# Combining the expert results: two of the four loads in halves, another order, and one batch summed on GpSimd

## The diff under test

Six loads instead of four, in the order batch 0 (k = 0), batch 0 (k = 1), batch 3 whole, batch 1 whole, batch 2 (k = 0), batch 2 (k = 1). A half reads 2 KB from each partition's 4 KB, and has a semaphore of its own, so that the first add of batches 0 and 2 waits for its half alone. GpSimd does both adds of batch 3, VectorE the six others. The stores are issued in the order batch 0, 1, 3, 2. All loads and stores remain in SyncE's one queue.

```diff
--- before.py
+++ after.py
@@ -226,8 +226,8 @@
         gu_full, silu_done, hid_done = sem("gu_full"), sem("silu_done"), sem("hid_done")
         dn_full, yo_done = sem("dn_full"), sem("yo_done")
         y_sent = [sem(f"y_sent{j}") for j in range(XRING)]
-        ld_y = [sem(f"ld_y{n}") for n in range(NB)]
-        add_step = sem("add_step")
+        ld_y = [[sem(f"ld_y{n}_{k}") for k in range(TOPK)] for n in range(NB)]
+        add_step, pool_add = sem("add_step"), sem("pool_add")
         stored = sem("stored")
 
         block = ctx.enter_context(nc.Block())
@@ -411,10 +411,17 @@
 
             for j in range(XRING):
                 sp.wait_ge(y_sent[j], len(range(j, RUN, XRING)) * 16)
-            for n in range(NB):
-                sp.dma_start(y_back[:, n, :, :].rearrange("p k c -> p (k c)"), ys_view[n, :, :]).then_inc(ld_y[n], 16)
-            for n in range(NB):
-                sp.wait_ge(add_step, 2 * (n + 1))
+            for n in (0, NB - 1, *range(1, NB - 1)):
+                if n in (0, NB - 2):
+                    for k in range(TOPK):
+                        sp.dma_start(y_back[:, n, k, :], ys_view[n, :, POS * k:POS * (k + 1)]).then_inc(ld_y[n][k], 16)
+                else:
+                    sp.dma_start(y_back[:, n, :, :].rearrange("p k c -> p (k c)"), ys_view[n, :, :]).then_inc(ld_y[n][0], 16)
+            for n in (0, 1, NB - 1, *range(2, NB - 1)):
+                if n == NB - 1:
+                    sp.wait_ge(pool_add, TOPK)
+                else:
+                    sp.wait_ge(add_step, TOPK * (n + 1))
                 sp.dma_start(out_view[n, :, :, :], X[:, TPB * n:TPB * (n + 1), :]).then_inc(stored, 16)
             sp.wait_ge(stored, 16 * NB)
 
@@ -563,6 +570,12 @@
                     in_=yo[:, s % XRING, :], in_offset=None, bounds_check=NO_DEST - 1, oob_is_err=False).then_inc(y_sent[s % XRING], 16)
 
             pipeline(pool, [(2, send)], beside={3: [lambda t=t: scatter(NB - 1, t) for t in range(TPB)]})
+            part = X[:, TPB * (NB - 1):TPB * NB, :].rearrange("p t c -> p (t c)")
+            pool.wait_ge(ld_y[NB - 1][0], 16)
+            for k in range(TOPK):
+                if k:
+                    pool.wait_ge(pool_add, k)
+                g.tensor_tensor(part, part, y_back[:, NB - 1, k, :], ALU.add).then_inc(pool_add, 1)
 
 
         @block.scalar
@@ -1025,13 +1038,14 @@
                 3: part[5:7],
                 4: [part[7], lambda: table_steps(EARLY, LATE, 0, 8)],
                 5: [lambda: table_steps(EARLY, LATE, 8, 16)]})
-            for n in range(NB):
-                dve.wait_ge(ld_y[n], 16)
+            for n in range(NB - 1):
                 part = X[:, TPB * n:TPB * (n + 1), :].rearrange("p t c -> p (t c)")
                 for k in range(TOPK):
+                    if k == 0 or n in (0, NB - 2):
+                        dve.wait_ge(ld_y[n][k], 16)
+                    if k:
+                        dve.wait_ge(add_step, TOPK * n + k)
                     v.tensor_tensor(part, part, y_back[:, n, k, :], ALU.add).then_inc(add_step, 1)
-                    if k == 0:
-                        dve.wait_ge(add_step, 2 * n + 1)
 
 
         @block.tensor
```

## The computation

```python
x = x + attn(_layernorm(x))             # Toeplitz mixer, 8 heads
x = x + xattn(_layernorm(x), ctx_1024)  # 16 heads
x = x + ffn(_layernorm(x))

def ffn(x):                             # per token, E = 8, K = 2
    routing = softmax(xf @ router_w.T)
    top_w, top_i = lax.top_k(routing, K)
    top_w = top_w / jnp.sum(top_w, axis=-1, keepdims=True)
    combine = combine.at[jnp.arange(N)[:, None], top_i].add(top_w)
    h = silu(einsum('nd,ehd->neh', xf, w_gate)) * einsum('nd,ehd->neh', xf, w_up)
    y = einsum('neh,edh->ned', h, w_down)
    return einsum('ned,ne->nd', y, combine)
```

## Baseline

| what | value |
|---|---|
| median of 3 runs | 286.03 us (285.32 to 287.15) |
| the profiled execution: its time, its span | 287.1 us, 285.4 us |
| busy share of the span: PE, DVE, ACT, POOL | 88%, 67%, 57%, 43% |
| first y_back load issued | 273.67 us |
| DVE busy, 277 to 283 us | 5.27 us of 6 |
| DMA share and rate, 276 to 281 us, for each us | 1.00 to 1.06, 342 to 430 GB/s |
| POOL busy, 274 to 285.4 us | 0.00 us |

### One profiled run, no edit

How to read it: one execution, slowest core, us unless ns; L and a number is a source line. 1 busy time by engine, 2 the same in 40 slices (tenths; PEclk the granted TensorE clock), 3 DMA queues, 4 the chain that set the end, 5 groups by cost and what they waited for, 6 DMA issues and landing times.

```text
span 285.4 us, 5730 instructions
## 1 busy us (share of the span) xinstructions
PE 250.8 (88%) x1700; PEld 215.0 (75%) x1700; DVE 190.0 (67%) x713; ACT 162.8 (57%) x343; POOL 124.1 (43%) x183
## 2 busy tenths in 40 slices
PE   6999998989989999999999999983897979999700
PEld 2758675676779999889988989872786979999600
DVE  5677748569659888998898889898275222222216
ACT  1666465464668777767776777660254646665400
POOL 7438899741101000106510650073137777776610
PEclk9999999999999999999999999999599999999955
DMA  6999999910004000001100110016776759984157
GB/s 178 320 229 203 199 202 200 200 19 0 2 1 149 0 0 3 1 0 40 37 3 0 40 39 3 0 47 183 203 214 201 215 149 291 336 262 121 42 175 266
DMA packets 38446, 34.05 MB, mean 119 GB/s; under 512 B 3581, under 2 KB 31234, under 8 KB 38288
## 3 DMA queue, kind: packets, MB, share of 16 engines
q1 hardware_dynamic: 34384, 28.50, 41.9%
q0 software_dynamic: 2272, 4.24, 4.2%
q10 hardware_dynamic: 1760, 0.94, 1.2%
HBM read 19.80 MB, written 14.32 MB: 120 GB/s over the span
## 4 chain that ended last, share of the span: by engine, by line
PE 53%; DVE 22%; issue 8%; DMA 7%; POOL 6%; SPq 2%; ACT 1%; DVEq 0%; POOLq 0%
PE num L1177 11%; DVE X L918 9%; PE bank L1252 7%; PE bank L1138 5%; PE num L1116 4%; POOL expert_out L561 4%; PE num L1262 3%; PE bank L245 3%; PE bank L246 3%; PE bank L247 3%; PE bank L1080 3%; PE num L245 2%; PE num L247 2%; PE num L246 2%; POOL dispatched L541 2%
## 5 line engine op out<-in xcount | busy, mean ns | idle before, releaser
L918 DVE SCALAR_TENSOR_TENSOR X<-num,rden,X 128x128 f32<-128x128 f32 x256 | 72.0, 343 | 6.6
L1177 PEld LDWEIGHTS num<-kvw_sb,q 128*128 128x128 f32 x512 | 66.4, 190 | 8.6 <-ACT q L580 2.6
L1177 PE MATMUL num<-kvw_sb,q 128*128 128x130 f32 x512 | 68.1, 276 | 2.1 <-DVE X L918 2.1
L541 POOL DMA_INDIRECT dispatched<-rows,slot_i x32 | 31.3, 977 | 52.5 <-DVE rows L984 44.0
L561 POOL DMA_INDIRECT expert_out<-yo,xb x39 | 38.1, 976 | 21.1 <-issue 11.0
L663 ACT ACTIVATE relu_z<-bank 128x512 f32<-128x512 f32 x64 | 38.0, 594 | 15.5 <-PE bank L247 15.4
L580 ACT ACTIVATE q<-relu_z 128x512 f32<-128x512 f32 x64 | 40.4, 632 | 6.7 <-DVE acc L837 0.8
L1018 DVE TENSOR_TENSOR hid<-bank,silu_g 128x256 f32<-128x256 f32 x39 | 16.4, 423 | 41.8 <-ACT silu_g L688 41.8
L1252 PE MATMUL bank<-xT,wgu_sb 128*128 128x128 f32 x312 | 43.2, 284 | 0.2 <-ACT xT L580 0.2
L1252 PEld LDWEIGHTS bank<-xT,wgu_sb 128*128 128x128 f32 x312 | 39.6, 199 | 0.5 <-issue 0.5
L245 PE MATMUL bank<-y2T_hi,feat_hi 128*128 128x512 f32 x64 | 30.3, 474 | 0.1
(11 more groups left out here) (170 smaller groups left out, 401.7 us busy)
## 6 DMA issues: line engine op xcount, KB each, us to landing
wgu_sb<-in_wgu SPq DMA_DIRECT2D x39, 256.0 KB, 3.7
dispatched<-pad_row SPq DMA_DIRECT2D x3, 2795.0 KB, 32.6
xb<-dispatched SPq DMA_DIRECT2D x39, 65.0 KB, 3.1
y_back<-expert_out SPq DMA_DIRECT2D x4, 512.0 KB, 4.9
wd_sb<-in_wd SPq DMA_DIRECT2D x1, 1024.0 KB, 4.8
out<-X SPq DMA_DIRECT2D x4, 256.0 KB, 2.4
X<-in_x SPq DMA_DIRECT2D x3, 256.0 KB, 6.4
expert_out<-yo,xb POOLq DMA_INDIRECT x39, 3.4
```

The costliest lines, as they stand in the source:

```text
L541: g.indirect_dma_start(out=xs, out_offset=bass.IndirectOffsetOnAxis(ap=slot_i[:, t, k:k + 1], axis=0), in_=rows[:, k, t, :], in_offset=Non ...
L918: v.scalar_tensor_tensor(tile_of(n, t), banks[:, t // 2, t % 2, 0:P], rden[:, h % 2, t:t + 1], tile_of(n, t), ALU.mult, ALU.add).then_inc( ...
L1177: nc.tensor.matmul(num[:, 2 * (h % 2) + t // 2, HA * (t % 2):HA * (t % 2 + 1)], q[:, h % 4, part], kvw_h, start=True, stop=True).then_inc( ...
```

## A guess before measuring

The prediction took VectorE's adds in the tail as the limit, by only a little over the transfers. A saving of 0.05 to 0.1 us and up to 0.2 us for bunched stores cancel, giving 286.0 us (285.0 to 287.1).

## On the chip

New time over old: 1.011, so slower.

| | kernel before | changed kernel |
|---|---|---|
| median (10 runs each) | 286.92 us (285.32 to 287.58) | 290.17 us (287.81 to 290.87) |
| the profiled execution: its time, its span | 287.1 us, 285.4 us | 289.73 us, 287.9 us |

The ratio is 1.011, interval 1.0081 to 1.0138: the change makes the kernel slower by 3 us. The forecast of 286.0 us (285.0 to 287.1) missed. 0.9 us of the distance lies in the base: the forecast started from the median of three runs of the kernel before (286.03 us), and ten runs have 286.92 us.

A forecast was written before the change was run, and what follows sets the result against it.

The forecast's parts named there:

- The step on sharing: In the tail, GpSimd's adds take about 1.3 us each beside VectorE's, which keep their 0.69 us.
- the sum: In the tail, batch 1 lands near 279.8, then four VectorE adds of 0.69 us end at 282.6, against 282.65.
- The strongest slow way named: In the tail, GpSimd's adds take 2.6 us each, delaying the last store: 287.2 us; slower by over 1%: chance 0.02.
- path of the forecast: In the tail, VectorE's adds end at 282.6 and GpSimd's two at 281.2, in time for the last store near 282.7.
- The term of the transfers: In the tail's loads, batch 1 lands near 279.8, where the third load did, and batch 2's halves by 281.1.

## Afterwards

### Why the prediction was wrong

The prediction was that VectorE's last add would end 0.05 us earlier and that nothing else in the tail would count. The add ended 2.0 us later after the first issue, and the span 2.8 us later.

**Main cause: the two adds given to GpSimd.** The change without the halving, so with the new order and GpSimd's two adds, is slower than before by 0.68% (1.0035 to 1.0102), some 2 us of the 3. The kernel before with nothing but two needless GpSimd adds beside VectorE's is slower by 0.62% (1.0029 to 1.0095). The second cause is the halving, which alone costs 0.38% (1.0004 to 1.0073), some 1.1 us; the change with the halving and the new order but all sums on VectorE costs 0.43% (1.0006 to 1.0081). That each of the two costs time is clear of noise. That GpSimd's adds cost more is what the medians say, but the intervals overlap. In the profiled executions the two overlap too: the tail, from the first issue to the end of the span, grew from 11.7 us by 2.1 us with the halving alone, by 2.5 us with GpSimd's adds and the new order, and by 2.8 us with all.

**The step on sharing failed.** The prediction held that a GpSimd add of 128x512 leaves VectorE's at 0.69 us, since the two had run side by side without harm at 64 us. But that VectorE operation read one operand from PSUM (its operand is called bank). The adds of the tail read both operands from SBUF, and so do GpSimd's. In the changed kernel such an add took 1.69 us, started while GpSimd's ran, and ended 0.55 us after it; in the kernel with the needless adds and in the change without the halving the stretched adds also ended 0.55 us after GpSimd's. Put beside the old kernel's eight adds, two needless GpSimd adds stretched them from 5.40 to 7.41 us; memsets in their place, which read nothing, left 5.40 us. The trace of before held the right rows, at 60 us in its timeline and for that GpSimd line by source:

```profile
60.36 1.40 DVE L801 SCALAR_TENSOR_TENSOR acc<-v_hist,coef_sb,acc 128x512 f32<-128x512 f32 x2
60.62 1.56 POOL L500 TENSOR_SCALAR X<-X,ln 128x128 f32<-128x128 f32 x1 [5.09 <-DVE xn L744]
...
L500 POOL TENSOR_SCALAR X<-X,ln x16: 439/446/4627, 23.6 to 63.1; 128x128 f32<-128x128 f32 x16
```

Here VectorE reads two SBUF tiles (v_hist and acc) and started first, and GpSimd's operation took 1.56 us instead of its usual 0.45, the median of 16. The Trainium skill, "SBUF — State Buffer", section "SBUF: two separate sides", says that a VectorE operation with two SBUF inputs and a GpSimd operation that reads SBUF take a shared port pair by an exclusive lock for the whole instruction. The runs agree: 1.63 to 1.75 us for a VectorE add beside GpSimd's adds, 0.69 us beside its memsets.

**A limit was missing from the sum.** The strongest slow way named was that the two engines disturb each other, with 2.6 us for each of GpSimd's adds, which would then hold back the last store. That they disturb each other was right, but in the changed kernel the loser was VectorE: GpSimd's adds ended at 281.8 with 1.26 us each. Neither path of the forecast had GpSimd's own end in it. Wherever GpSimd worked late, the span ended 6.1 us after its last instruction (6.10 to 6.14 in four kernels), and its closing DRAIN, the instruction with which it finishes its part of the kernel, fills 5.9 us of that. In the kernel before GpSimd's last instruction ends at 272.1 and its DRAIN at 278.0, and this can't bind. In the changed kernel it sets 287.9, while the last store had landed at 287.2; in the kernel before the end comes 0.4 us after the last landing. So 0.3 us of its slowdown comes from there, and 1 us in the change without the halving, where the last store landed at 285.5 and the span ended at 286.9. Five needless memsets in the old kernel cost 0.49% when they ended at 281.7 and nothing (1.0004, interval 0.998 to 1.0028) when they ended at 274.1.

**The term of the transfers was mis-sized.** Batch 1, third in line, was to land where the third load of before did, 6.1 us after the first issue. It landed at 7.2, and the last load at 8.8 instead of 7.4. The halved loads were taken to move as fast as whole ones, which ran at 410 to 430 GB/s; behind the first halves the rate fell to 120 GB/s, and stayed mostly at 340 to 370. With the halves alone the last load landed at 9.6. More loads are not needed for it: four unsplit loads written in pieces of 2 KB landed last at 9.0 us and cost 0.48% (1.0015 to 1.0081), though each of them also took 0.60 us to issue instead of 0.43. Halving only the third load in line cost 0.4 us of landing time and no measurable time (1.0015, interval 0.9989 to 1.004). What the valley of the rate consists of stays open, as does whether the number of loads adds to it.

**What was right.** The halved first load did start VectorE early (2.66 us after the issue instead of 3.58, more than the 0.5 us forecast), and as forecast this was worth nothing, since the adds that count wait for batch 1. The stores did bunch, for more than the 0.2 us forecast: with the adds late, three stores ran in one lump from 284 us, and the last took 2.7 us to land instead of 2.3.

The 2.0 us of the last add are thus 1.0 us of late landing of batch 1 and 1.0 us of the stretched add. The last store adds 0.5 us (2.8 us from the last add to its landing, 2.3 before) and the wait at the end 0.3 us; these are the 2.8 us.

### What to carry to other kernels

Before work is moved to GpSimd beside VectorE, compare operands, not only sizes: an overlap in the trace prices the move only if both engines read their operands from the same memories as the new pair. Look also at when GpSimd would finish: here the kernel couldn't end before 6.1 us after its last instruction, so an engine that ends early is of use just because it ends early. And where loads already run at 423 GB/s without a gap, cutting their pieces in half buys an early first landing with later ones behind it; those decided.

### What the runs showed that was not expected

- The distance from GpSimd's last instruction to the end of the span, 6.10 to 6.14 us in four kernels whatever the instruction was. In them SyncE's last wait was 0.5 to 2.3 us instead of 0.2. What fills that time is GpSimd's closing DRAIN, which ended 5.9 us after GpSimd's last instruction in the kernel before too, and with the early memsets. What the DRAIN does in that time no run shows.
- Loads into 64 partitions moved at 164 to 266 GB/s, against 423 for loads into 128, though each partition was written in pieces of the same 4 KB.
- A load whose pieces were 2 KB instead of 4 KB took SyncE 0.60 us to issue instead of 0.43. A half load, with as many pieces as a whole one, took the same 0.43. A load of 64 partitions, with half as many pieces, took 0.59, so the number of pieces alone doesn't set the time.
